# Node-tile numbers loaded into registers in pieces of eight or five instead of ten, in two aggregation loops of a graph network

### What does this kernel compute?

```python
# layer 0: attention over edges (4 heads), per destination node
e = attn_src[:, src_idx] + attn_dst[:, dst_idx]
e = jnp.where(e >= 0, e, NEG_SLOPE * e)
e = e * edge_weight[None, :]
e_exp = jnp.exp(e - jnp.max(e))
denom = jax.ops.segment_sum(e_exp.T, dst_idx, num_segments=num_nodes).T
alpha = e_exp / (denom[:, dst_idx] + 1e-10)
msg = h[:, src_idx] * alpha[..., None]
out = jax.vmap(lambda m: jax.ops.segment_sum(m, dst_idx, num_segments=num_nodes))(msg)
...
# layer 1: mean per (node, edge type), then one weight per type
index = row * N_EDGE_TYPE + edge_type
sums = jax.ops.segment_sum(x[col], index, num_segments=num_segments)
cnt = jax.ops.segment_sum(jnp.ones((index.shape[0],), dtype=x.dtype), index, num_segments=num_segments)
out = (sums / jnp.maximum(cnt, 1.0)[:, None]).reshape(N, N_EDGE_TYPE * C) @ weights
```

### What does the change do?

Where twenty tile numbers of an attention group were loaded as ten and ten, they are loaded as eight, eight and four, on TensorE and on VectorE. Where ten of a typed group were loaded at once, they are loaded as five and five. Each piece is loaded just ahead of the first instruction that uses it, and the two semaphore waits of a look-up stand once, behind its first load.

```diff
--- before.py
+++ after.py
@@ -23,6 +23,7 @@
 EC = 416
 HALF = 10
 GROUP = 2 * HALF
+FEW_TILES = 8
 TILES = -(-((E + NT * (P - 1)) // P) // GROUP) * GROUP
 STEPS = TILES // GROUP
 COLS = TILES + GROUP + 12
@@ -1071,12 +1072,14 @@
                 mm.then_inc(turned, 1)
 
             def look(g):
-                bs = node_tiles(k, mybir.EngineType.PE, btile, g * HALF, HALF)
-                pe.wait_ge(copied, g + 2)
-                pe.wait_ge(weighed, g + 1)
-                for j in range(HALF):
-                    mm = pe.matmul(pterm[:, j * TERMS:(j + 1) * TERMS], codeT[:, j, :], invb[:, ds(bs[j], 1), :],
-                                   start=True, stop=True)
+                for a in range(0, HALF, HALF // 2):
+                    bs = node_tiles(k, mybir.EngineType.PE, btile, g * HALF + a, HALF // 2)
+                    if a == 0:
+                        pe.wait_ge(copied, g + 2)
+                        pe.wait_ge(weighed, g + 1)
+                    for j in range(a, a + HALF // 2):
+                        mm = pe.matmul(pterm[:, j * TERMS:(j + 1) * TERMS], codeT[:, j, :],
+                                       invb[:, ds(bs[j - a], 1), :], start=True, stop=True)
                 mm.then_inc(looked, 1)
 
             def body(i, last):
@@ -1151,12 +1154,13 @@
             def body(i, last):
                 for h in range(2):
                     g = i * 2 + h
-                    bs = node_tiles(k, mybir.EngineType.DVE, btile, i * GROUP + h * HALF, HALF)
                     for j in range(HALF):
+                        if j % (HALF // 2) == 0:
+                            bs = node_tiles(k, mybir.EngineType.DVE, btile, i * GROUP + h * HALF + j, HALF // 2)
                         n = h * HALF + j
                         dve.wait_ge(rdone, i * GROUP + n + 1 + GROUP)
                         dve.wait_ge(added, i * GROUP + n + 4)
-                        dve.tensor_tensor(acc[:, ds(bs[j], 1), 0:D], acc[:, ds(bs[j], 1), 0:D],
+                        dve.tensor_tensor(acc[:, ds(bs[j % (HALF // 2)], 1), 0:D], acc[:, ds(bs[j % (HALF // 2)], 1), 0:D],
                                           pacc[:, n % 4:n % 4 + 1, 0:D], ALU.add).then_inc(added, 1)
                         if j == 2 and not last:
                             encode(g + 2, h)
@@ -1765,12 +1769,13 @@
 
             def destinations(h, g):
 
-                for q in range(2):
-                    bs = node_tiles(k, mybir.EngineType.PE, btile, g * AH + q * HALF, HALF)
-                    pe.wait_ge(copied, g * 2 + 3)
-                    pe.wait_ge(eused, g + 1)
-                    for j in range(HALF):
-                        n = q * HALF + j
+                for a in range(0, AH, FEW_TILES):
+                    bs = node_tiles(k, mybir.EngineType.PE, btile, g * AH + a, min(FEW_TILES, AH - a))
+                    if a == 0:
+                        pe.wait_ge(copied, g * 2 + 3)
+                        pe.wait_ge(eused, g + 1)
+                    for j in range(len(bs)):
+                        n = a + j
                         mm = pe.matmul(pterm[:, n * TERMS:(n + 1) * TERMS], codeT[:, n, :],
                                        adb[:, ds(bs[j], 1), :], start=True, stop=True)
                 mm.then_inc(look, 1)
@@ -1934,9 +1939,10 @@
                     g = i * 2 + h
                     ahead = not (last and h == 1)
                     for j in range(AH):
-                        if j % HALF == 0:
-                            bs = node_tiles(k, mybir.EngineType.DVE, btile, i * AG + h * AH + j, HALF)
-                        add(i, h, j, bs[j % HALF])
+                        if j % FEW_TILES == 0:
+                            bs = node_tiles(k, mybir.EngineType.DVE, btile, i * AG + h * AH + j,
+                                            min(FEW_TILES, AH - j))
+                        add(i, h, j, bs[j % FEW_TILES])
                         if ahead and j == 2:
                             scores(i + h, 1 - h, g + 1)
                         if ahead and j == 6:
```

### What did one profiled run look like?

The page is one execution under the profiler, slowest core; times in us unless marked ns, Lnnn a source line. Parts: engine busy times, 40 slices in busy tenths (PEclk is TensorE's granted clock), DMA queues, the critical chain, the costliest instruction groups (busy, mean ns, idle before and its releaser), DMA issues. The chain is left out here.

```text
span 5210.2 us, 79730 instructions
## 1 busy us (share of the span) xinstructions
PE 3677.4 (71%) x22693; PEld 2854.2 (55%) x22694; DVE 2397.3 (46%) x7724; ACT 1353.4 (26%) x3470; POOL 1731.4 (33%) x1822
## 2 busy tenths in 40 slices
PE   5410066665299999444566668879899877977988
PEld 2310044442188875233445556659788756856877
DVE  6930155556521120799545541244322354554672
ACT  0000245551022223355333323225322200100122
POOL 4777676661677740000677720000000000001010
PEclk6555577776579999555777768869899988988999
DMA  2000133331100013111555520027200023323310
GB/s 98 21 3 3 50 100 97 97 98 32 36 4 3 3 37 148 58 61 60 134 148 148 147 42 13 2 76 223 65 0 0 2 96 106 127 93 106 128 42 25
DMA packets 307157, 356.07 MB, mean 68 GB/s; under 512 B 224241, under 2 KB 255303, under 8 KB 305409
## 3 DMA queue, kind: packets, MB, share of 16 engines
q1 hardware_dynamic: 237312, 233.68, 14.2%
q0 software_dynamic: 69632, 119.86, 9.3%
HBM read 273.77 MB, written 100.96 MB: 72 GB/s over the span
## 5 line engine op out<-in xcount | busy, mean ns | idle before, releaser
L1027 POOL DMA_INDIRECT rows<-table,meta_src x440 | 416.7, 947 | 731.0 <-PEq L1096 597.2
L415 POOL DMA_INDIRECT slots_src<-meta_dst,row_src x440 | 432.7, 983 | 260.8 <-issue 133.7
L2187 PEld LDWEIGHTS ph<-yT,w 128*128 128x128 f32 x4048 | 488.0, 193 | 42.0 <-issue 32.8
L2187 PE MATMUL ph<-yT,w 128*128 (+1 forms) x4048 | 503.3, 278 | 8.1 <-ACTq L2218 4.4
L1027 POOL DMA_INDIRECT rows<-table,meta_dst x440 | 416.7, 947 | 192.4 <-issue 100.0
L2234 ACT ACTIVATE h<-ph,b 128x128 f32<-128x128 f32 x1000 | 285.9, 368 | 704.2 <-PE pm L2192 610.6
L415 POOL DMA_INDIRECT slots_dst<-pay,row_dst x416 | 401.5, 965 | 186.7 <-issue 126.4
L2265 DVE TENSOR_TENSOR hm<-h,pm 128x512 f32<-128x512 f32 x200 | 137.5, 687 | 632.5 <-ACT h L2234 632.5
L1090 PE MATMUL pacc<-rows,oh 128*128 128x256 f32 x880 | 300.9, 495 | 174.9 <-DMA rows<-table,meta_src 158.2
L1572 PE MATMUL po<-parts,block 128*128 128x256 f16 (+1 forms) x3750 | 417.7, 273 | 1.1 <-DVEq L1651 1.1
L2207 PE MATMUL po<-w,hm 128*128 128x256 f32 x1600 | 398.8, 392 | 0.8 <-DVE hm L2265 0.8
(11 more groups left out here) (430 smaller groups left out, 5996.8 us busy)
## 6 DMA issues: line engine op xcount, KB each, us to landing
block<-cells_src SPq DMA_DIRECT2D x75, 800.0 KB, 4.4
block<-cells_dst SPq DMA_DIRECT2D x50, 800.0 KB, 4.3
table<-row SPq DMA_DIRECT2D x25, 896.0 KB, 3.6
segments<-stage SPq DMA_DIRECT2D x163, 128.0 KB, 1.7
cells_src<-segments SPq DMA_DIRECT2D x652, 32.0 KB
cells_dst<-turned SPq DMA_DIRECT2D x25, 800.0 KB, 5.4
w<-in_f_w SPq DMA_DIRECT2D x4, 2048.0 KB, 9.6
rows<-table,meta_dst POOLq DMA_INDIRECT x440, 2.8
```

The source lines that it names most:

```text
L415: pool.indirect_dma_start(out=S.slots, out_offset=bass.IndirectOffsetOnAxis(ap=S.row[:, c:c + 1], axis=0), in_=pay[:, c, :], in_offset=Non ...
L1027: pool.indirect_dma_start(out=rows[:, slot, :], out_offset=None, in_=table, in_offset=bass.IndirectOffsetOnAxis(ap=idx[:, n, field:field + ...
L2187: mm = pe.matmul(ph[g % 2][:, j, :], w1[:, c, n * P:(n + 1) * P], k.yT[:, c, ds(t * P, P)], start=(c == 0), stop=(c == KC - 1))
```

### What were the times without the change?

| | |
|---|---|
| median time | 5206.7 us |
| profiled execution, its own time | 5212.0 us |
| its span | 5210.2 us |
| TensorE matmul busy | 3677.4 us (71%) |
| VectorE busy | 2397.3 us (46%) |
| GpSimd busy | 1731.4 us (33%) |
| ScalarE busy | 1353.4 us (26%) |
| attention loop's 440 gathers, busy | 416.7 us |
| typed loop's 440 gathers, busy | 416.7 us |

### Did it help?

The kernel now needs 0.82% less time.

The changed kernel takes 5164.85 us (median, 5164.01 to 5165.25), the kernel before beside it 5206.88 us: ratio 0.9918, 95% interval 0.9906 to 0.993. That is 42 us less, outside the range that was given.

The account below looks back on a forecast made before the run. GpSimd's gathers were taken to bound the typed loop, with loads on TensorE and VectorE also on the attention loop's path. Terms of -1.5 and +0.9 us net -0.6 us, times 22 about -13 us: 5194 us, range 5168 to 5212.

Parts of the forecast that it names:

- The reading of the two durations: Register loads: about 1.08 or 2.3 us, read as one or two memory lines touched; shorter pieces would touch two less often.
- TensorE's term: Attention loop, ahead of look-ups: three mostly short loads expose about 4.2 us against 3.3 with two, +0.9 us a group.
- VectorE's term: Attention loop: 2.8 us load goes, eighth-tile load costs about 1.3 us, sixteenth-tile load hides; -1.5 us a group.
- The ceiling: Attention loop's gathers: idle some 60 us beyond 440 x 0.30, the most a faster TensorE and VectorE could give.
- The typed loop: Typed loop: bound by GpSimd's gathers at 1.25 us a row tile, so nothing expected from its loads of five.
- The way to a slower kernel: Load time a draw independent of length: third TensorE load costs 1.7 us a group, about 5222 us; chance of slower 0.13.

### Why was the prediction wrong?

The prediction was 5194 us with a range down to 5168 us; the change took 42 us off, to 5164.85 us. The sum behind it had two terms for each of the 22 groups of the attention loop, -1.5 us on VectorE and +0.9 us on TensorE, and nothing from the typed loop.

**The main cause.** A register load from the table is fast only when it starts at a multiple of four values. Loads of ten put the second one of group g at value 20 g + 10, off such a multiple, where ten values take 2.3 to 2.4 us; loads of eight, eight and four always start on one and take 0.59, 0.59 and 0.34 us. So the attention loop's gathers span 549.0 us in place of 594.2 us, which is the whole gain. With the change in the attention loop alone, but the table moved by one value, the loads of eight took 1.94 us and the kernel 5222.74 us; with the old two loads, the second started two values earlier and made longer by them, that second load took 0.86 us and the kernel 5166.04 us.

**The reading of the two durations: wrong, and the rest follows from it.** The prediction saw loads of 1.08 and of 2.3 us with the median halfway, took it that a load touches one or two memory lines, and priced the short pieces, which it thought would mostly take the shorter time, at 1.3 to 1.4 us each. The two levels were one for the first and one for the second load of each group, which single loads in the old trace show already (1070 ns and 2283 ns on VectorE, 1085 and 2403 ns on TensorE in one group). The halfway median only said that half of the loads were slow, not which half. Nor is 1.08 us a floor: loads of eight from a good start took 0.59 us, loads of four 0.34 us.

**TensorE's term had the wrong sign.** Three loads were to hold TensorE up for 4.2 us a group ahead of its look-ups against 3.3 us with two, +0.9 us. That idle time fell from 72.9 to 31.5 us, 3.3 to 1.4 us in each of 22 groups: -1.9 us.

**VectorE's term was too small.** VectorE waited 2.8 us for the second load of ten, behind its work on a group's new maximum. These did go, as foretold (issue ahead of the adds 61.3 to 0.4 us), and the load at the sixteenth tile is hidden; but the load at the eighth was priced at 1.3 us and takes 0.59. That makes about -2.2 us where -1.5 us was foretold.

**The ceiling was named, but not the point where it cuts.** GpSimd's pace, 1.25 us a gather, leaves 25.0 us for a group that took 27.1 us. The two terms together, about -4.1 us, are twice what could be won; 45.2 us came off the gathers' span, and the other half shows as VectorE waiting for gathered rows, 57.8 us in place of 16.8. The figure of "some 60 us at most" also counted about 14 us that GpSimd was idle ahead of its first gather (192.4 us idle and 416.7 us busy make 609.1 us, but from the start of the first gather to the end of the last it is 595.1 us); the gathers' span against their pace gives 594.2 - 549.0 = 45 us. And since either engine's term alone nearly closes the gap of 2.1 us, either alone gives the gain: 5166.7 us with VectorE's pieces alone, 5168.57 us with TensorE's. VectorE's wait for gathered rows is 21.2 and 24.3 us in these two, little above the 16.8 us before: nearly all that one term frees is used up.

**The typed loop: right.** Its gathers span 549.6 us before and 548.9 us after, and with its loads put back to ten the kernel takes 5165.73 us. There the pieces of five start on a multiple of four only once in four: those take 0.59 us, the others 1.2 us. That costs nothing because GpSimd is slower.

**The way to a slower kernel: it did not come.** The prediction named about 5222 us in case a load's time is a draw that doesn't depend on its length. It is no draw: a load's time follows from its start and length and repeats within some 5%, but for the first load of the attention loop on each engine, which takes 0.2 to 0.3 us longer. That the kernel with the table moved by one value came to 5222.74 us is chance: there every load was off a multiple of four.

The Trainium skill, in "Runtime: NRT & Kernel Launch", section "Instruction fetch mechanics", puts a register load at about 200 ns for each register even in bulk; for a table in SBUF, as here, that section has no figure of its own. This case comes near it only off a multiple of four values (ten in 2.3 us, eight in 1.94 us, 230 to 240 ns each); from a multiple of four, twelve values took 0.86 us, 71 ns each, and the measurement decides. The same skill's "DMA: Bandwidth & Descriptors", section "Latency and other measured facts", gives a floor of about 600 ns for a `tensor_load`; four values took 0.34 us here, so it isn't one for these loads from SBUF.

### What carries over to other kernels?

When a sequencer loads several table values into registers, choose pieces so that each starts at a multiple of four values and is a whole number of fours long, even if it fetches more than is used; the number of loads matters less than their starts. When an instruction has two durations, look at single ones in order of time before giving it an average: the slow half can be exactly the half that stands on the path. And when two engines each lose time in a loop that a third engine could run faster, take that third engine's pace as the bound first: the savings don't add up beyond it.

### What was not expected of the hardware?

Register loads from SBUF, as measured on VectorE and TensorE, shortest to longest, in both loops of the eight kernels traced here (some 1640 loads; the first of a loop on each engine is left out):

| values | start at a multiple of four | other starts |
|---|---|---|
| 4 | 0.33 to 0.35 us | 0.96 to 1.01 us |
| 5 | 0.58 to 0.62 us | 1.18 to 1.25 us |
| 8 | 0.59 to 0.62 us | 1.84 to 1.95 us |
| 10 | 1.06 to 1.11 us | 2.28 to 2.44 us |
| 12 | 0.85 to 0.88 us | - |

No load is an exception, and how far off the multiple a start is makes no difference: loads of five from one, two and three values behind it took the same 1.18 to 1.25 us. On a multiple of four, each further four values cost about 0.26 us (4, 8, 12 values), and each value left over about as much again (5 values as 8; 10 values 0.48 us above 8). Off it, each value costs 0.23 to 0.25 us. So twelve values from a good start are faster than ten. That four values move as one fetch is what these times suggest; the fetches themselves don't show in a trace.
